# Degree-only blocks as 128x1024, loaded on ScalarE's queue instead of SyncE's

**Profiler page.** The page is one execution under the profiler, slowest core; times in us unless marked ns, Lnnn a source line. Parts: engine busy times, 40 slices in busy tenths (PEclk is TensorE's granted clock), DMA queues, the critical chain, the costliest instruction groups (busy, mean ns, idle before and its releaser), DMA issues.

```text
span 1084.7 us, 9597 instructions
## 1 busy us (share of the span) xinstructions
PE 932.0 (86%) x2528; PEld 461.6 (43%) x2528; DVE 720.8 (66%) x1190; ACT 349.3 (32%) x917; POOL 33.0 (3%) x40
## 2 busy tenths in 40 slices
PE   0085697697698797998989999999998989999996
PEld 0032242243243342434444444444455666757543
DVE  1255467566566659667585857576569897959586
ACT  5623422522432342231403030201035343535144
POOL 0000000000000000000000000000000000000122
PEclk9998899799799999999999999999999999999998
DMA  9999989979989899899999898998878787788494
GB/s 316 332 389 390 353 299 408 382 292 396 346 306 391 320 349 418 331 395 362 355 376 354 370 365 371 335 352 353 308 289 328 269 321 259 289 324 315 179 338 176
DMA packets 88889, 363.34 MB, mean 335 GB/s; under 512 B 9872, under 2 KB 10000, under 8 KB 56080
## 3 DMA queue, kind: packets, MB, share of 16 engines
q1 hardware_dynamic: 86544, 358.72, 86.8%
q10 hardware_dynamic: 2304, 4.20, 1.0%
HBM read 358.68 MB, written 4.19 MB: 335 GB/s over the span
## 4 chain that ended last, share of the span: by engine, by line
PE 62%; DMA 28%; ACT 4%; DVE 2%; issue 2%; SPq 1%; POOL 0%; POOLq 0%; DVEq 0%; ACTq 0%
PE prod L520 50%; DMA natural<-adj_n 17%; DMA stream<-adj_t 11%; ACT natural L419 4%; PE prod L528 3%; PE prod L532 3%; PE prod L530 3%; PE support L503 1%; PE deg_ps L510 1%; DVE lo L665 1%; SPq L355 1%; DVE pair_sum L616 1%; PE turned L542 1%; SPq L377 0%; POOL rstd L403 0%
## 5 line engine op out<-in xcount | busy, mean ns | idle before, releaser
L520 PE MATMUL prod<-stream,scaled 128*128 128x512 f32 x1296 | 599.4, 616 | 83.0 <-DMA stream<-adj_t 81.5
L520 PEld LDWEIGHTS prod<-stream,scaled 128*128 128x128 f32 x1296 | 248.8, 197 | 408.3 <-issue 329.4
L419 ACT ACTIVATE natural<-natural 128x512 f32<-128x512 f32 x312 | 196.1, 629 | 324.1 <-DMA natural<-adj_n 323.6
L616 DVE TENSOR_TENSOR pair_sum<-stream 128x1024 f32<-128x1024 f32 x120 | 146.4, 1220 | 109.0 <-DMA stream<-adj_t 107.6
L645 DVE TENSOR_TENSOR out_acc<-prod,out_acc 128x512 f32<-128x512 f32 x224 | 151.5, 685 | 85.9 <-PE prod L520 85.9
L520 PE MATMUL prod<-cache,scaled 128*128 (+1 forms) x432 | 190.7, 596 | 8.0 <-ACT scaled L431 8.0
L520 PEld LDWEIGHTS prod<-cache,scaled 128*128 128x128 f32 x432 | 82.3, 191 | 108.8 <-issue 100.3
L616 DVE TENSOR_TENSOR pair_sum<-cache 128x1024 f32<-128x1024 f32 x58 | 70.7, 1220 | 82.6 <-DMA cache<-adj_t 81.1
L622 DVE TENSOR_TENSOR quad_sum<-pair_sum 128x512 f32<-128x512 f32 x162 | 110.9, 685 | 1.9
L455 ACT ACTIVATE hi<-stream 128x512 fp32r<-128x512 f32 x144 | 82.3, 623 | 84.8 <-PE prod L532 43.1
L431 ACT ACTIVATE scaled<-support,d_is 128x128 f32<-128x128 f32 x64 | 18.2, 368 | 275.6 <-issue 245.8
(11 more groups left out here) (35 smaller groups left out, 265.2 us busy)
## 6 DMA issues: line engine op xcount, KB each, us to landing
stream<-adj_t SPq DMA_DIRECT2D x198, 1024.0 KB, 7.2
natural<-adj_n SPq DMA_DIRECT2D x312, 256.0 KB, 5.8
cache<-adj_t SPq DMA_DIRECT2D x58, 1024.0 KB, 9.4
xt<-x_t SPq DMA_DIRECT2D x16, 256.0 KB, 2.6
cache<-x_n SPq DMA_DIRECT2D x16, 256.0 KB, 5.2
out<-cache ACTq DMA_DIRECT2D x16, 256.0 KB, 2.7
w_sb<-weight SPq DMA_DIRECT2D x1, 64.0 KB, 1.8
```

The lines of the kernel that those rows point to most:

```text
L419: nc.scalar.activation(block_in, block_in, ACT.Copy, accum_out=far_parts[:, b, n:n + 1])\
L520: ins = nc.tensor.matmul(prod[:, bank, :], s_k[:, b, :], chunk(b), start=(b == 0), stop=(b == B - 1))
L616: nc.vector.tensor_tensor(pair_sum[:, :, :], chunk[:, 0:2, :], chunk[:, 2:4, :], ALU.add).then_inc(pair_done, 1)
```

**Starting point.**

| what | value |
|---|---|
| time, median of 3 runs | 1084.88 us (1084.04 to 1093.33) |
| the profiled execution | span 1084.7 us |
| busy share of the span | TensorE 86%, VectorE 66%, ScalarE 32% |
| DMA over the span | 363.34 MB, mean 335 GB/s |
| start of TensorE's work after the degree matmuls of row 0 to row 10, by the chain of waits, us | 57.82, 141.53, 223.53, 302.81, 374.64, 440.40, 503.17, 564.41, 622.60, 679.32, 736.04 |

**Computes.**

```python
# x: 8192 x 128, adj: 8192 x 8192 (symmetric pattern, values not symmetric), weight: 128 x 128, all f32
degree = jnp.sum(adj, axis=1)
d_is = degree ** (-0.5)
normalized_adj = d_is[:, None] * adj * d_is[None, :]
support = x @ weight
out = normalized_adj @ support
return _layernorm(x + out, axis=-1)
```

**Modification.** Far blocks become 128x1024 (two neighbouring column blocks, 512 KiB) where both lie in the row's far part, in a ring of four, and each is summed by one activation. Their loads are issued by ScalarE: four at the start, and the load into a freed place behind the next sum. SyncE no longer issues or waits for far blocks; `load_order` still sets where ScalarE's sums stand and where SyncE puts the kept chunks. The feature tile of row k+1 is issued in the middle of step k's loads instead of ahead of them. To make room, `row_acc_old` (whose place the ring shares) holds ten rows instead of twelve and `quad_sum` has one buffer instead of two, with a wait ahead of it. The constants by which VectorE's order is laid out are changed too.

```diff
@@ -32,11 +32,12 @@
 NEAR = 3
 RING = 4
 BANKS = 4
-FAR_RING = 6
+FAR_RING = 4
+FAR_W = 2
 EPS = 1e-5
-LOAD_TIME = 0.85
-LOAD_LATENCY = 0.55
+LOAD_TIME = 0.74
+LOAD_LATENCY = 0.6
 SUM_TIME = 0.7
 SPLIT_TIME = 0.75
 SPLIT_SOONER = 1.5
@@ -44,7 +45,7 @@
 KEPT_FIRST, KEPT_STEP = 1, 3
 XR = 8
 X_ROW = S - 1 - 2 * NEAR
-OLD = 12
+OLD = 10
 TAIL = 2
 FIRST_SPLIT = 11
@@ -72,6 +73,21 @@
 def far_count(r):
     return max(0, S - 1 - NEAR - r)
+
+
+def far_pieces(r):
+
+    first = r + NEAR + 1
+    pieces = []
+    while first < S:
+        end = min(S, first - first % FAR_W + FAR_W)
+        pieces += [(first, end - first, b) for b in range(B)]
+        first = end
+    return pieces
+
+
+def far_before(r):
+    return sum(len(far_pieces(t)) for t in range(r))
 def kept_count(r):
@@ -105,23 +121,25 @@
     kept = [("kept", d) for d in range(kept_count(k + 1))] if k + 1 < S else []
-    far = [("far", n) for n in range(far_count(k + 1))] if k + 1 < S else []
+    far = [("far", n) for n in range(len(far_pieces(k + 1)))] if k + 1 < S else []
     if k < 0:
         out = []
         while kept or far:
-            out += kept[:1] + far[:3]
-            kept, far = kept[1:], far[3:]
+            out += kept[:1] + far[:3 * FAR_W]
+            kept, far = kept[1:], far[3 * FAR_W:]
         return out
-
-
     streams = [("stream", m) for m in range(stream_count(k))]
-    head = cached_count(k) + 1
-    extras = far[:head] + kept + far[head:]
-    out, room, extras = streams[:RING] + extras[:head], streams[RING:-TAIL], extras[head:]
-    for i, s in enumerate(room):
-        out += extras[len(extras) * i // len(room):len(extras) * (i + 1) // len(room)]
-        out.append(s)
+    head = FAR_W * (cached_count(k) + 1)
+    extras = [(what, 1 / FAR_W if what[0] == "far" else 1.0) for what in far[:head] + kept + far[head:]]
+    first = FAR_W * (cached_count(k) + 1) if far else cached_count(k) + 1
+    out, room, extras = streams[:RING] + [e for e, _ in extras[:first]], streams[RING:-TAIL], extras[first:]
+    total, put = sum(w for _, w in extras), 0.0
+    for i, stream in enumerate(room):
+        while extras and (put < total * (i + 1) / len(room) - 1e-6 or i == len(room) - 1):
+            out.append(extras[0][0])
+            put += extras.pop(0)[1]
+        out.append(stream)
     return out + streams[-TAIL:]
...
@@ -215,7 +234,7 @@
         row_acc_new = sb("row_acc_new", [P, S - OLD, C])
-        with nc.sbuf_tensor("natural", [P, FAR_RING, C], F32) as natural:
+        with nc.sbuf_tensor("natural", [P, FAR_RING, FAR_W * C], F32) as natural:
             with nc.sbuf_tensor("row_acc_old", [P, OLD, C], F32) as row_acc_old:
                 pass
         hi = ctx.enter_context(nc.sbuf_tensor("hi", [P, SPLIT_RING, B, C], F32R))
@@ -330,17 +349,16 @@
                 sp.dma_start(x_res[:, p % XR, :, :], x_n[chunk_of(S - 1, p)])\
                     .then_inc(xres_loaded[p % XR], 16)
-            far_seen = 0
             load_xt(0)
             for k in range(-1, S):
-                if k >= 0 and k + 1 < S:
-                    load_xt(k + 1)
                 if k == S - 2:
                     sp.wait_ge(chunk_multiplied, S * (X_ROW + 1 + NEAR) + NEAR + 1)
                     for p in range(XR):
                         load_x_res(p)
-                for kind, m in load_order(k):
+                for n, (kind, m) in enumerate(load_order(k)):
+                    if n == stream_count(k) // 2 and 0 <= k < S - 1:
+                        load_xt(k + 1)
                     if kind == "stream":
                         q = stream_before(k) + m
                         if q >= RING:
@@ -367,17 +385,6 @@
                         sp.dma_start(cache[:, at:at + B * C],
                                      adj_t[r + d, r].rearrange("p b c -> p (b c)"))\
                             .then_inc(kept_loaded[d], 16)
-                    if kind == "far":
-                        r, n = k + 1, m
-                        for b in range(B):
-                            z = B * far_seen + b
-                            if z >= FAR_RING:
-
-                                sp.wait_ge(natural_summed, z - FAR_RING + 1)
-                            sp.dma_start(natural[:, z % FAR_RING, :],
-                                         adj_n[r, r + NEAR + 1 + n, b])\
-                                .then_inc(natural_loaded[z % FAR_RING], 16)
-                        far_seen += 1
         @block.gpsimd
@@ -406,20 +413,33 @@
         @block.scalar
         def _(act):
-            far_seen = [0]
-
-            def sum_far_chunk(r, n):
+            pieces = [(r, *piece) for r in range(S) for piece in far_pieces(r)]
+
+            def load_far(z):
+
+                if z >= len(pieces):
+                    return
+                if z >= FAR_RING:
+                    act.wait_ge(natural_summed, z - FAR_RING + 1)
+                r, first, blocks, b = pieces[z]
+                at = first % FAR_W * C
+                act.dma_start(natural[:, z % FAR_RING, 0:blocks * C],
+                              adj_n[r, first // FAR_W, b, :, at:at + blocks * C])\
+                    .then_inc(natural_loaded[z % FAR_RING], 16)
+
+            def sum_far_piece(r, n):
                 if n == 0 and r > 0:
                     act.wait_ge(far_reduced, r)
-                for b in range(B):
-                    z = B * far_seen[0] + b
-                    act.wait_ge(natural_loaded[z % FAR_RING], 16 * (z // FAR_RING + 1))
-                    block_in = natural[:, z % FAR_RING, :]
-                    nc.scalar.activation(block_in, block_in, ACT.Copy,
-                                         accum_out=far_parts[:, b, n:n + 1])\
-                        .then_inc(natural_summed, 1)
-                far_seen[0] += 1
+                first, blocks, b = far_pieces(r)[n]
+                z = far_before(r) + n
+                act.wait_ge(natural_loaded[z % FAR_RING], 16 * (z // FAR_RING + 1))
+                piece = natural[:, z % FAR_RING, 0:blocks * C]
+                nc.scalar.activation(piece, piece, ACT.Copy,
+                                     accum_out=far_parts[:, b, n // B:n // B + 1])\
+                    .then_inc(natural_summed, 1)
+                if z >= 1:
+                    load_far(z + FAR_RING - 1)
             def scale_support(r):
...
@@ -469,13 +489,15 @@
                 act.dma_start(out[chunk_of(S - 1, p)], result[:, p % 2, :, :])\
                     .then_inc(stored[p % 2], 16)
+            for z in range(FAR_RING):
+                load_far(z)
             for k in range(-1, S - 1):
                 if k >= 0:
                     for pos in range(cached_count(k)):
                         split_high(k, pos)
                 for kind, m in load_order(k):
                     if kind == "far":
-                        sum_far_chunk(k + 1, m)
+                        sum_far_piece(k + 1, m)
                     if kind == "stream":
                         pos = cached_count(k) + m
                         if pos == S - TAIL:
@@ -604,7 +626,7 @@
                 if last and r > 0:
                     dve.wait_ge(degree_parts_ready, r)
                 ins = nc.vector.tensor_tensor(row_parts[:, :] if last else row_acc(r),
-                                              row_acc(r), quad_sum[:, n % 2, :], ALU.add)
+                                              row_acc(r), quad_sum[:, :], ALU.add)
                 ins.then_inc(row_parts_ready if last else row_added, 1)
                 if not last:
                     added[0] += 1
@@ -619,7 +641,9 @@
                     dve.wait_ge(row_added, added[0])
                 add_row()
                 dve.wait_ge(pair_done, n + 1)
-                nc.vector.tensor_tensor(row_acc(r) if first else quad_sum[:, n % 2, :],
+                if added[0]:
+                    dve.wait_ge(row_added, added[0])
+                nc.vector.tensor_tensor(row_acc(r) if first else quad_sum[:, :],
                                         pair_sum[:, 0, :], pair_sum[:, 1, :],
                                         ALU.add).then_inc(quad_done, 1)
                 if not first:
@@ -667,8 +691,8 @@
                         .then_inc(lo_ready, 1)
             def sum_far(r):
-                dve.wait_ge(natural_summed, B * sum(far_count(t) for t in range(r + 1)))
-                nc.vector.tensor_reduce(far_sum[:, :], far_parts[:, :, 0:far_count(r)], AX_X,
+                dve.wait_ge(natural_summed, far_before(r + 1))
+                nc.vector.tensor_reduce(far_sum[:, :], far_parts[:, :, 0:len(far_pieces(r)) // B], AX_X,
                                         ALU.add).then_inc(far_reduced, 1)
             def finish_degree(r):
@@ -773,7 +797,7 @@
         "adj_t": np.ascontiguousarray(blocks.transpose(3, 0, 5, 4, 1, 2)).reshape(S, S, P, B, C),
-        "adj_n": np.ascontiguousarray(blocks.transpose(0, 3, 1, 2, 4, 5)).reshape(S, S, B, P, C),
```

(10 more changed lines are left out.)

**Estimate beforehand.** Loads bound the kernel up to about 565 us, then TensorE; 1084.9 us less 34 (about 32 in seven steps at 385 GB/s, perhaps 2 from step 0 and the tile's wait) gives 1051 us, range 1034 to 1073 us, 8 in 10.

**Effect.** New time over old: 0.957, so faster.

The changed kernel takes 1041.05 us (median of four runs, 1039.57 to 1045.36) against 1089.11 us for the kernel before in the same comparison: a ratio of 0.957, 95% interval 0.9524 to 0.9615. The profiled execution, the slowest of the four, has a span of 1043.4 us, 41.3 us under that of before.

A forecast was written before the change was run, and what follows sets the result against it.

The forecast's parts named there:

- The low end of the range: 1034 us, the time if the load-bound steps ran at 400 GB/s.
- What holds the kernel: Loads bound the kernel up to about 565 us; from 622.60 us on TensorE's floor of 56.7 us a step.
- The sum of steps 1 to 7: At 385 GB/s they take 76, 71, 65, 63, 60, 57 and 56.7 us, about 32 us less than before.
- Step 0: With the shorter wait ahead of the feature tile, it adds perhaps 2 us of gain.
- SyncE's single order: SyncE's waits, 211.6 us for ScalarE and 126.3 us for the feature tile, hold up column chunks that could start.
- The feature tile's wait: SyncE waits 126.3 us for the feature tile while column chunks could start; no separate gain was given.
- Wider blocks: ScalarE is given fewer, longer sums; no size was given.
- The way to the other side: ScalarE's loads burst, taking half the engines; first six steps 3 us longer each, 1103 us; slower by over 1%: 0.08.

**Why the time was forecast well and the reason was not.**

**The main cause.** The change made the kernel 4.3% faster (1041.05 against 1089.11 us), and the larger part comes from the size of the ring of degree-only blocks, which grew from 1.5 to 2 MiB. With the ring alone enlarged in the old kernel (eight blocks of 128x512 instead of six, with the room made for them) it took 1057.56 us, ratio 0.971. With the changed kernel's ring cut to three blocks (1.5 MiB) and nothing else changed it took 1075.55 us, ratio 0.987. While the degree-only blocks of row 0 load (25 to 50 us), the old kernel moves 333 GB/s and the one with the larger ring 399. Taking one part at a time back out of the changed kernel costs 3.0% for the ring, 0.7% for the place of the feature tile (1050.68 us, near the noise) and 0.1% for the queue (1047.34 us). Put into the old kernel alone, the queue gave as much as the ring (0.972); why it adds so little to the rest is said below.

**The second cause.** The feature tile can be loaded only when TensorE has used the one before; SyncE waits for that, and every load behind it waits too. Issued in the middle of a step instead of ahead of it, the tile gave 0.989 alone (1075.1 us). The two ratios multiplied, 0.971 x 0.989 = 0.960, make up nearly all of the 0.957. The kernel nearest to both together without the second queue (SyncE, eight blocks of 128x512, later tile, new layout of the orders) took 1048.47 us, ratio 0.963.

**What was luck.** The prediction never named the ring's bytes. Everything that it did name (loads on another queue, the later tile, fewer and longer sums) is still there when the changed kernel's ring is cut to three blocks, and that kernel took 1075.55 us, beyond the 1073 us at which the stated range ends. The forecast took the DMA to be full and so came near the time without the part that filled it. It also fell short: by the medians of the same comparison the change won 48 us, where 34 was forecast. The low end of the range, 1034 us, was said to be 400 GB/s; with TensorE's floor kept, the same sum gives 1038 us.

**What holds the kernel: right.** The prediction said that loads, not TensorE, set the first eight steps, with TensorE's floor at 56.7 us a step. From step 8 on, up to the split steps, a step takes 56.7 us as before, and all of the 41 us by which the profiled executions differ has been won ahead of the first split step (751.39 against 792.8 us).

**The sum of steps 1 to 7: right in total, by errors that cancel.** It was forecast at 385 GB/s and 449 us for the seven steps; they took 450.9 us. In detail they differ: steps 1 and 2 ran at 408 and 416 GB/s, faster than the rate that was taken as full, and took 73.2 and 65.8 us where 76 and 71 were forecast; steps 3 and 6 took 71.7 and 61.1 us where 65 and 57 were forecast. In step 3 the rate was the forecast 385 GB/s, but 27.6 MB moved in it, not the 25.2 MB of its 24 chunks; where the rest came from was not followed up.

**Step 0: mis-sized.** The prologue and step 0 were given 2 us together with the tile's wait; they gave 11.2 us (row 1's degree done at 130.33 instead of 141.53 us). The window from 57.82 to 141.53 us had shown a DMA share of 0.91 as well, so the same rate should have been put to this stretch. Two parts of the change bring this, each by itself: in the old kernel row 1's degree matmuls start at 140.58 us, with the ring alone enlarged at 127.36 us, with ScalarE's queue alone at 127.93 us, and with the later tile alone at 140.60 us. By the profiled executions step 0 gave some 9 us more than forecast and steps 1 to 7 some 2 us less; the rest of the 10 us between the forecast 1051 and the measured 1041 us lies within the spread of the executions (the profiled one took 1045.36 us).

**SyncE's single order as the reason: wrong in its larger half.** The prediction said that SyncE's wait of 211.6 us for ScalarE to free a block holds up column chunks, and that moving those loads to another queue brings the gain. With everything else of the change kept and SyncE issuing the blocks again, SyncE still waited 198.8 us for ScalarE, and the kernel took 1047.34 us, ratio 0.958 against 0.957 with the second queue. With three blocks in the ring SyncE waited 284.0 us for ScalarE, and again the two queues agree: 0.989 on SyncE's (1078.98 us), 0.987 on ScalarE's (1075.55 us). These two pairs have the later tile. The Trainium skill, page "DMA: Bandwidth & Descriptors", section "Issuing engines are not separate DMA queues", says that loads of different issuing engines run on the same DMA engines and that issuing from several saves only issue time. These two pairs agree; where a wait stood in SyncE's queue, as in the two pairs that follow, the second queue saved more than that.

In the two pairs with the tile ahead of the step the second queue is worth 2.8% and 1.9%: 1.000 against 0.972 in the old kernel (1063.48 us with the move alone), and 0.983 against 0.964 in the changed one (1069.49 and 1050.68 us). There SyncE stands in the wait for the tile's place at the start of a step, and only loads of another queue can go on: in the old kernel with the move alone the DMA ran at 399 GB/s in the last 4 us of such a wait, where the old kernel itself fell to 37. So the move is a second road to the same idle DMA time, and hardly a gain on top of the later tile and the larger ring.

**The feature tile's wait: right in kind.** Between 300 and 304 us the old kernel moved 37 GB/s, and SyncE stood in that wait until 302.06 us; with the larger ring alone the hole was still there (27 GB/s for 4 us). Issued later in the old kernel, the tile saved 15 us (1075.1 against 1090.14 us). The prediction put what both of SyncE's waits cost in steps 1 to 7 into one sum of 32 us and did not say how much of it was the tile's.

**Wider blocks: not a cause.** The prediction named fewer, longer sums as a help. At 2 MiB with the later tile and SyncE's queue, blocks of 128x512 took 1048.47 us and blocks of 128x1024 took 1047.34 us (0.963 and 0.958, overlapping intervals; the load order differs too); at 1.5 MiB both gave 0.989 (there the layout of the orders differed too). With the tile ahead of the step, 2 MiB of wide blocks with the new layout did worse than 2 MiB of narrow blocks with the old one (0.983 against 0.971). The Trainium skill, page "Perfetto Trace Analysis", section "DMA Optimizations", says that batching several small transfers into larger ones, for example from 2 KB to 4 or 8 KB, can improve throughput dramatically. These pairs show no such gain from rows of 2 KB to rows of 4 KB.

**The way to the other side: did not come.** It was that ScalarE's loads come in a burst and take half of the DMA engines. They came at a fairly even pace, for the most part one of 524 KB every 3.8 us, which is 139 of the 411 GB/s between 100 and 200 us, a third. The price that exists is small: the first scaled features come 7 us later (TensorE starts at 64.57 instead of 57.82 us), as column chunks now load beside row 0's degree-only blocks (SyncE issues the first four from 3.66 us on, instead of 50.28 us); step 0 wins that back.

**What stays open.** On ScalarE's queue six blocks of 128x512 (0.972, tile ahead) did better than three of 128x1024 (0.987, tile later) at the same 1.5 MiB. There a place is loaded again only behind the sum of the next block, so one block of the ring is always missing in flight, and a wide one is missed more. That is argued from the code and was not tried. If it is so, the near equality of the two queues with the later tile may hide a small gain of the second queue against the loss of that block. On SyncE's queue the larger ring also shortens SyncE's wait for ScalarE (from 211.6 to 126.6 us with narrow blocks, from 284.0 to 198.8 us with wide ones), so there the runs do not part the bytes in flight from the order in which SyncE issues. On ScalarE's queue no column chunk stands behind that wait, and the fourth block is worth as much.

**What to carry to other kernels.**

When a change to a load path bundles a queue, a block size and a ring, ask first how many bytes are in flight; here 0.5 MiB more was worth about 3% on SyncE's queue with blocks of either width, and on ScalarE's with wide ones (narrow ones were not measured there). The total of a wait in the issuing queue's list did not say what it cost: 198.8 us of it cost 0.1% in one kernel, and another of 126.3 us cost 1.1% in the old one, where the DMA's share fell in that very stretch. Look at slices of a few us. And a forecast that hits the time through "the DMA will be full" has not yet said which part fills it; run the parts singly before building on one.

**What the runs showed of the hardware.**

- The rate of one core's loads can be well above what the old kernel ever held for long: 408 and 416 GB/s over steps of 73.2 and 65.8 us. The 385 GB/s of the best 100 us before was not its ceiling; the old kernel's page already shows slices of 27 us at 408 and 418.
- A DMA share near 1 doesn't mean the best rate: from 25 to 50 us the old kernel showed 0.94 and 333 GB/s, with the larger ring 1.04 and 399. Share rose by 11%, bytes by 20%.
- Two queues did not share the DMA engines half and half: with 1.5 to 2 MiB of the ring against four column chunks of 1 MiB, the ring's queue got a third of the bytes between 100 and 200 us. That is also about its part of the work (11 of the 30 chunks of step 0, 10 of the 28 of step 1), so it is no rule of how two queues share.
